# Last tile's third attention in two head groups, part of the rank comparisons on GpSimd, and alpha and step 0's copies moved

## The diff under test

- Start: ScalarE copies tile 0's q2 before it waits for `alpha`, and VectorE copies k1 before it. In step 0 the copies of q1 and v1 out of PSUM are VectorE's, behind its two minimum reductions, where they were ScalarE's. TensorE makes two filler matmuls more between the first two transposes and two more before the first projections.
- Last tile's dl: its scores go to four banks, heads 0 to 3 in `s_even` and `s_odd`, heads 4 to 7 in `o_b` and `m0`; minimum, exp, division, transposes, copies and the weighting by v run by these two head groups. The first minimum stands between the two parts of the first softmax of the router.
- Expert 0's work in that stretch is put in another order: `out0` of tiles 4 to 7 comes behind the indices.
- Ranks: GpSimd makes the comparisons of tiles 4, 5 and 6, the comparison of tile 7 with itself, and those of tiles 4 to 6 with tile 7. VectorE keeps tiles 0 to 3, tile 7 against tiles 0 to 6, and tiles 0 to 3 against tile 7. The ties of GpSimd's tiles take two instructions in place of one.

```diff
+        PAIRED, TURNED = 2 * (NT - 1), NT - 1
+        S_PAIR, O_PAIR = ((s_even, s_odd), (o_b, m0)), (s_even, s_odd)
+        LAST_DVE = 4
+        ahead_pool_s, tie_s = sems("ahead_pool_s tie_s")
...
@@ -250,7 +256,7 @@
         HID0 = ([(c, 0, 4, b) for c, b in enumerate((m1, s_even, s_odd, o_b))]
-                + [(c, 4, NT - 1, b) for c, b in enumerate((m0, s_even, s_odd, m1))]
+                + [(c, 4, NT - 1, b) for c, b in enumerate((m1, o_b, m1, o_b))]
                 + [(c, NT - 1, NT, m1) for c in range(FC)])
...
+            def ranks_before(t, n):
+                w = (t + 1) * P
+                nc.gpsimd.tensor_scalar(ties[:, t, :], prob_row[:, t * P:w], r_prob[:, t:t + 1], None,
+                                        ALU.is_equal).then_inc(tie_s, 1)
+                first = t * P if t == NT - 1 else 0
+                nc.gpsimd.tensor_scalar(ahead[:, t, first:w], prob_row[:, first:w], r_prob[:, t:t + 1], None, ALU.is_lt)
+                if t < NT - 2:
+                    nc.gpsimd.tensor_scalar(ahead[:, t, w:T - P], prob_row[:, w:T - P], r_prob[:, t:t + 1], None,
+                                            ALU.is_le)
+                pool.wait_ge(tie_s, n)
+                nc.gpsimd.tensor_tensor(ties[:, t, :], ties[:, t, :], before[:, :], ALU.mult).then_inc(ahead_pool_s, 1)
+            pool.wait_ge(row_sb, 2)
+            pool.wait_ge(f_prob, 1)
+            ranks_before(5, 1)
             rstd(mv_c, rstd_c, c_mv, c_rstd, NT)
+            ranks_before(6, 2)
+            ranks_before(4, 3)
+            pool.wait_ge(row_sb, 3)
+            pool.wait_ge(f_prob, 2)
+            ranks_before(NT - 1, 4)
+            for t in range(LAST_DVE, NT - 1):
+                nc.gpsimd.tensor_scalar(ahead[:, t, T - P:T], prob_row[:, T - P:T], r_prob[:, t:t + 1], None,
+                                        ALU.is_le).then_inc(ahead_pool_s, 1)
             pool.wait_ge(x3_s, NT)
             nc.gpsimd.tensor_tensor(b20_x[:, NT - 1, :], rows_all[:, NT - 1, D:2 * D], b20_b[:, :], ALU.add).then_inc(b20_x_s, 1)
...
-            act.wait_ge(alpha_in, 16)
-            nc.scalar.activation(alpha[:, 1:2], alpha[:, 0:1], ACT.Exp, scale=-1.0).then_inc(alpha_exp, 1)
...
-                queries(q1[:, :, :], chunks(m1), q1_mm, q1_sb, nA)
-                out_of_psum(v1[:, :, :], by_head(m0), v1_mm, v1_sb, nA)
+                if b:
+                    queries(q1[:, :, :], chunks(m1), q1_mm, q1_sb, nA)
+                    out_of_psum(v1[:, :, :], by_head(m0), v1_mm, v1_sb, nA)
...
             queries(q2[:, :, :], chunks(m0), q2_mm, q2_sb, 1)
+            act.wait_ge(alpha_in, 16)
+            nc.scalar.activation(alpha[:, 1:2], alpha[:, 0:1], ACT.Exp, scale=-1.0).then_inc(alpha_exp, 1)
             step(0, False, False, True)
             step(1, True, False, True)
...
+            def exp_pair(h):
+                act.wait_ge(dl_low, PAIRED + 2 * h + 2)
+                if h == 0:
+                    act.wait_ge(dl_tmm, both(NT - 1))
+                for par in range(2):
+                    for c in range(2 * h, 2 * h + 2):
+                        last = nc.scalar.activation(probs[:, par, c, :], chunks(S_PAIR[h][par])[:, c, :], ACT.Exp,
+                                                    bias=low[:, par, c:c + 1], scale=-1.0,
+                                                    accum_out=wsum[:, par, c:c + 1])
+                last.then_inc(dl_exp, 1)
+            def turned_pair(h):
+                act.wait_ge(dl_tmm, PAIRED + h + 1)
+                nc.scalar.copy(probs_t[:, :, 2 * h:2 * h + 2, :],
+                               chunks(t_bank[h]).rearrange("p (a c) n -> p a c n", a=2)).then_inc(dl_tsb[0], 1)
...
             nc.scalar.activation(r_exp[:, 0:NT - 1, :], r_less[:, 0:NT - 1, :], ACT.Exp).then_inc(f_exp, 1)
-            exp_half(0, dl_low, dl_tmm, NT - 1, dl_exp, NT)
-            exp_half(1, dl_low, dl_tmm, NT - 1, dl_exp, NT)
+            exp_pair(0)
+            exp_pair(1)
+            turned_pair(0)
             hidden0(3)
-            turned(0, dl_tmm, dl_tsb, NT)
+            turned_pair(1)
+            out_of_psum(pair(att_bt, 0), pair(chunks(O_PAIR[0]), 0), ob_mm, ob_sb, NT)
+            out_of_psum(pair(att_bt, 1), pair(chunks(O_PAIR[1]), 1), ob_mm, ob_sb, NT + 1)
             hidden0(4)
-            turned(1, dl_tmm, dl_tsb, NT)
             hidden0(5)
             hidden0(6)
-            out_of_psum(att_bt[:, :, :], chunks(o_b), ob_mm, ob_sb, NT)
-            hidden0(7)
             out_of_psum(ht_all[:, (NT - 1) * P:T], t_even[:, 0:P], ct_mm, ct_sb, NT)
             out_of_psum(lg_all[:, NT - 1, :], t_odd[:, 0:E], cl_mm, cl_s, NT)
             act.wait_ge(f_less, 2)
             nc.scalar.activation(r_exp[:, NT - 1, :], r_less[:, NT - 1, :], ACT.Exp).then_inc(f_exp, 1)
+            hidden0(7)
...
             copy(xc_t[:, :, :], chunks(t_odd)[:, 0:2, :], n_mm, n_sb, 1)
+            copy(k1[:, :, :], chunks(m1), k1_mm, k1_sb, 1)
             dve.wait_ge(alpha_exp, 1)
             V.tensor_scalar(alpha[:, 1:2], alpha[:, 1:2], 1.0, None, ALU.add).then_inc(alpha_s, 1)
             dve.wait_ge(alpha_s, 1)
             V.reciprocal(alpha[:, 2:3], alpha[:, 1:2]).then_inc(alpha_s, 1)
             dve.wait_ge(alpha_s, 2)
             V.tensor_scalar(alpha[:, 3:4], alpha[:, 2:3], -1.0, 1.0, ALU.mult, ALU.add).then_inc(alpha_s, 1)
-            copy(k1[:, :, :], chunks(m1), k1_mm, k1_sb, 1)
...
+                if not b:
+                    dve.wait_ge(q1_mm, nA)
+                    V.tensor_scalar(q1[:, :, :], chunks(m1), -SCALE, None, ALU.mult).then_inc(q1_sb, 1)
+                    copy(v1[:, :, :], by_head(m0), v1_mm, v1_sb, nA)
                 copy(k2[:, :, :], chunks(m1), k2_mm, k2_sb, nA)
                 divide(0, d1_exp, d1_rec, d1_w, nA, alpha[:, 2:3])
...
@@ -802,6 +858,8 @@
                 V.tensor_tensor(r_less[:, t0:t1, :], lg_all[:, t0:t1, :], per_tile(r_max, t0, t1), ALU.subtract).then_inc(f_less, 1)
                 if rank is not None:
                     before_earlier(rank)
+                if low_between is not None:
+                    low_between()
                 dve.wait_ge(f_exp, r)
                 done(V.tensor_reduce(r_sum[:, t0:t1], r_exp[:, t0:t1, :], AX.X, ALU.add))
                 V.reciprocal(r_prob[:, t0:t1], r_sum[:, t0:t1]).then_inc(f_prob, 1)
...
-            probabilities(1, 0, NT - 1)
-            lowest(dl_mm, dl_low, dl_exp, NT - 1, NT)
+            def lowest_pair(h):
+                dve.wait_ge(dl_mm, TURNED + h + 1)
+                if h == 0:
+                    dve.wait_ge(dl_exp, both(NT - 1))
+                for par in range(2):
+                    V.tensor_reduce(low[:, par, 2 * h:2 * h + 2], chunks(S_PAIR[h][par])[:, 2 * h:2 * h + 2, :], AX.X,
+                                    ALU.min).then_inc(dl_low, 1)
+            def divide_pair(h):
+                dve.wait_ge(dl_exp, PAIRED + h + 1)
+                V.reciprocal(rsum[:, :, 2 * h:2 * h + 2], wsum[:, :, 2 * h:2 * h + 2]).then_inc(dl_rec, 1)
+                dve.wait_ge(dl_rec, PAIRED + h + 1)
+                V.tensor_tensor(probs[:, :, 2 * h:2 * h + 2, :], probs[:, :, 2 * h:2 * h + 2, :],
+                                rsum[:, :, 2 * h:2 * h + 2].unsqueeze(3).broadcast_to([P, 2, 2, P]),
+                                ALU.mult).then_inc(dl_w, 1)
+            probabilities(1, 0, NT - 1, low_between=lambda: lowest_pair(0))
+            lowest_pair(1)
+            divide_pair(0)
             copy(prob_row[:, 0:4 * P], o_a[:, :], row_mm, row_sb, 1)
-            divide(0, dl_exp, dl_rec, dl_w, NT, 1.0)
+            divide_pair(1)
             copy(prob_row[:, 4 * P:(NT - 1) * P], m1[:, 0:(NT - 5) * P], row_mm, row_sb, 2)
-            divide(1, dl_exp, dl_rec, dl_w, NT, 1.0)
             choices(1, 0, NT - 1)
             dve.wait_ge(row_sb, 2)
             dve.wait_ge(f_prob, 1)
             ranks_before(0)
             ranks_before(1)
-            ranks_before(2)
             dve.wait_ge(x3_mm, NT)
             dve.wait_ge(xb2_s, NT)
             V.tensor_tensor(rows_all[:, NT - 1, D:2 * D], m0[:, 0:D], xb2[:, :], ALU.add).then_inc(x3_s, 1)
             dve.wait_ge(x3_s, NT)
             stats(rows_all[:, NT - 1, D:2 * D], stat_c, mv_c, c_mv, NT)
+            ranks_before(2)
+            normed(rows_all[:, NT - 1, 0:D], rows_all[:, NT - 1, D:2 * D], mv_c, rstd_c, c_rstd, c_h, NT)
             ranks_before(3)
-            normed(rows_all[:, NT - 1, 0:D], rows_all[:, NT - 1, D:2 * D], mv_c, rstd_c, c_rstd, c_h, NT)
-            ranks_before(4)
-            probabilities(2, NT - 1, NT, rank=5)
-            choices(2, NT - 1, NT, rank=5)
-            ranks_before(6)
+            probabilities(2, NT - 1, NT)
+            choices(2, NT - 1, NT)
+            dve.wait_ge(f_prob, 2)
+            V.tensor_scalar(ahead[:, NT - 1, 0:T - P], prob_row[:, 0:T - P], r_prob[:, NT - 1:NT], None,
+                            ALU.is_lt).then_inc(ahead_s, 1)
             dve.wait_ge(row_sb, 3)
```

(148 more changed lines are left out.)

## What the kernel has to compute

```python
x = x + L0_xattn(layernorm(x), ctx)   # two crossed softmax attentions, 8 heads of 64
                                      # out = out1 * sigmoid(alpha) + out2 * (1 - sigmoid(alpha)), then @ Wout + bout
x = x + L0_ffn(layernorm(x))          # top-1 of 8 gates, capacity by token order, one shared matrix We
x = x + L1_xattn(layernorm(x), ctx)   # softmax(q k^T / 8) v, 8 heads, @ Wo + bo   ("dl" in the kernel)
x = x + L1_ffn(layernorm(x))          # top-1 of 8 experts, relu(h @ W1[e] + b1[e]) @ W2[e] + b2[e]

# routing of L1_ffn: within one expert the tokens are ordered by falling probability
order = lexsort((-top1_prob, top1_idx))
keep  = position_in_group < ceil(T / E * 1.25)     # 160; a token beyond it goes to expert 0
```

## Baseline

| | |
|---|---|
| time, median of 3 runs | 249.36 us (248.93 to 249.87) |
| profiled execution, own time | 250.28 us |
| span of its trace | 248.5 us |
| mean granted TensorE clock | 0.983 of full speed |
| busy TensorE / VectorE / ScalarE / GpSimd | 223.1 / 171.6 / 142.7 / 76.0 us |

### One profiled run, no edit

How to read it: one execution, slowest core, us unless ns; L and a number is a source line. 1 busy time by engine, 2 the same in 40 slices (tenths; PEclk the granted TensorE clock), 3 DMA queues, 4 the chain that set the end, 5 groups by cost and what they waited for, 6 DMA issues and landing times.

```text
span 248.5 us, 5959 instructions
## 1 busy us (share of the span) xinstructions
PE 223.1 (90%) x1990; PEld 179.9 (72%) x1990; DVE 171.6 (69%) x519; ACT 142.7 (57%) x575; POOL 76.0 (31%) x171
## 2 busy tenths in 40 slices
PE   5497896999999999999999999999877998899990
PEld 2474784887797798789779878978754577749980
DVE  2227659778977987897898789789655788613340
ACT  2127537667875765877676577867772753005630
POOL 4001025021512442160244216022414401076453
PEclk9959999999999999999999999999999999999998
DMA  5990002003002100300300040000000000064000
GB/s 134 342 267 0 3 26 82 3 3 106 4 22 70 36 21 0 106 0 21 95 11 21 0 106 0 21 1 3 21 3 0 22 3 22 3 169 108 17 30 26
DMA packets 14096, 11.97 MB, mean 48 GB/s; under 512 B 1461, under 2 KB 11496, under 8 KB 14080
## 3 DMA queue, kind: packets, MB, share of 16 engines
q1 hardware_dynamic: 12960, 9.97, 13.2%
q0 software_dynamic: 752, 1.64, 2.4%
q10 hardware_dynamic: 368, 0.16, 0.3%
HBM read 9.73 MB, written 2.15 MB: 48 GB/s over the span
## 4 chain that ended last, share of the span: by engine, by line
PE 44%; issue 18%; DVE 18%; ACT 7%; POOL 6%; DMA 5%; POOLq 0%; DVEq 0%; ACTq 0%
PE m L940 10%; ACT probs L479 4%; PE s_even L952 4%; PE m L944 4%; PE t_odd L958 4%; PE o_a L976 4%; POOL rstd_b L348 3%; PE t_even L1337 3%; DMA alpha<-_L_xattn_alpha_attn_dram 2%; DVE probs L652 2%; DVE low L640 2%; PE m L987 2%; DMA xg<-rows_dram,g_idx 2%; DVE k L633 2%; DVE h_b L629 1%
## 5 line engine op out<-in xcount | busy, mean ns | idle before, releaser
L479 ACT ACTIVATE probs<-s_even,low 128x128 f32<-128x128 f32 x96 | 34.2, 377 | 8.1 <-DVE low L640 8.1
L479 ACT ACTIVATE probs<-s_odd,low 128x128 f32<-128x128 f32 x96 | 34.7, 402 | 0.0
L940 PE MATMUL m<-xc_t,wk 128*128 128x128 f32 x192 | 27.5, 287 | 0.2
L940 PEld LDWEIGHTS m<-xc_t,wk 128*128 128x128 f32 x192 | 23.8, 194 | 4.5 <-issue 2.5
L944 PE MATMUL m<-wv,xc_t 128*128 128x512 f32 x48 | 25.5, 613 | 0.0
L652 DVE SCALAR_TENSOR_TENSOR probs<-probs,alpha,rsum 128x512 f32<-128x512 f32 x32 | 24.3, 760 | 1.1
L952 PE MATMUL s_even<-k,q 64*128 64x128 f32 x128 | 19.3, 293 | 6.2 <-DVE k L633 3.2
L479 ACT ACTIVATION_READ_ACCUMULATOR probs<-s_odd,low 128x1 f32 x96 | 23.1, 241 | 0.0
L952 PEld LDWEIGHTS s_even<-k,q 64*128 64x128 f32 x128 | 16.2, 196 | 9.3 <-issue 5.1
L479 ACT ACTIVATION_READ_ACCUMULATOR probs<-s_even,low 128x1 f32 x96 | 20.6, 215 | 0.0
L940 PE MATMUL m<-xc_t,wq 128*128 128x128 f32 x128 | 19.1, 295 | 0.3 <-DVE xc_t L633 0.3
(11 more groups left out here) (258 smaller groups left out, 543.8 us busy)
## 6 DMA issues: line engine op xcount, KB each, us to landing
w<-in_L_ffn_W_dram SPq DMA_DIRECT2D x16, 256.0 KB, 3.0
rows_dram<-rows_all SPq DMA_DIRECT2D x8, 128.0 KB, 1.7
wq<-in_L_xattn_Wq_dram SPq DMA_DIRECT2D x3, 256.0 KB, 5.3
wk<-in_L_xattn_Wk_dram SPq DMA_DIRECT2D x3, 256.0 KB, 6.0
wv<-in_L_xattn_Wv_dram SPq DMA_DIRECT2D x3, 256.0 KB, 6.5
x_in<-in_x_dram SPq DMA_DIRECT2D x8, 64.0 KB, 1.8
out_dram<-acc SPq DMA_DIRECT2D x2, 256.0 KB, 2.4
ctx_in<-in_ctx_dram SPq DMA_DIRECT2D x7, 64.0 KB, 2.0
```

Source lines behind the costliest of these rows:

```text
L479: last = nc.scalar.activation(probs[:, par, c, :], chunks(s_bank[par])[:, c, :], ACT.Exp, bias=low[:, par, c:c + 1], scale=-1.0, accum_out ...
L940: last = mm(chunks(bank)[:, c, :], w[:, c * P:(c + 1) * P], src, start=True, stop=True)
```

## On the chip

New time over old: 1.009, so slower.

The changed kernel takes 251.94 us (median of 13 runs, 250.14 to 252.46); the kernel before took 249.87 us beside it (13 runs, 247.82 to 251.27). The ratio is 1.009, with a 95% interval of 1.0063 to 1.0117: slower by 0.9%, where 3% faster was forecast. The profiled execution took 251.42 us, its span is 249.7 us (248.5 before) and the mean granted TensorE clock 0.964 (0.983 before).

The account below looks back on a forecast made before the run. Chains of dependent work at the start and end, not TensorE's load, were taken to set the pace. 249.36 - 4.7 (start) - 2.6 (end) = 242.1 us, range 239.5 to 245.5.

Parts of the forecast that it names:

- The price of a GpSimd comparison: Ranks at the end: GpSimd's roughly 4,200 columns of comparisons should take 7 us and fit.
- the way to be wrong: GpSimd's comparisons at 3.3 ns a column take 14 us, delay last tile and ranks 5 us: 250.4 us; slower 0.03.
- Sign and size of the ranks: Behind the last residual sum, VectorE loses three tiles of ranks, some 1.6 us of which delayed the end; 0.4 off.
- Contention: Ranks at the end: GpSimd and VectorE slow each other; 0.4 us taken off the gain.
- The start: Step 0: earlier k1 copy and first exp gain 4.7 us net, carried through since every later step hangs on it.
- The mechanism: Start: k1 copied at about 8.4 us, first exp near 12.2 instead of 18.04, some 5.8 us earlier.
- The term given back: Start: 1.1 us of the earlier first exp lost to the load of tile 1's rows and a low TensorE clock.
- The head groups: Last tile: exps about 0.6 us sooner, expert 0's work out from between; residual sum about 1.4 us earlier.

## Looking back

### Why the prediction was wrong

The main cause: the comparisons given to GpSimd hold up the ranks by 4.3 us, more than the start gained. GpSimd's last comparison ended 13.24 us behind the last tile's residual sum, where VectorE alone had needed 8.96 us before. With all comparisons back on VectorE, and everything else of the change kept, the kernel took 245.93 us (ratio to before 0.9887, interval 0.9829 to 0.9944); with GpSimd's comparisons alone on the kernel before it took 253.56 us (1.0183, 1.0101 to 1.0266). The complete change took 251.94 us (1.009).

- **The price of a GpSimd comparison** is the step that failed. The prediction took it from GpSimd's copy of 512 columns in 0.61 us and came to 7 us for some 4,200 columns (512 of them are the multiplications of the ties). The copy's rate alone makes 5.0 us of them; how the rest was reckoned it does not say. The traces show 0.60 us for 128 columns and 1.88 us for 640 with VectorE idle, so (1.88 - 0.60) / 512 = 2.5 ns a column, and 2.40 us for 640 beside a busy VectorE. All of GpSimd's rank instructions in the changed kernel add up to 15.9 us. The prediction had named this as the way to be wrong (14 us, held up by 5 us, 250.4 us in all), though it gave all outcomes but "faster" 6% together, while a row of additions at 3.3 ns a column spoke for it. Only the route differed: the last tile was not held up, since the comparisons ahead of its `rstd_c` (GpSimd's small step of the last layer norm) ended at 200.00 us, before VectorE's statistics let `rstd_c` start at 201.27. The queue behind it cost the time. A copy is the wrong row for a comparison.
- **Sign and size of the ranks:** 1.2 us of gain (1.6 for the tiles taken from VectorE, 0.4 off for contention) was forecast, 4.3 us of loss measured. VectorE did get free, its last comparison ended at 208.40 us, but nothing could use it: it then stood idle for 5.53 us. Its relief was small besides: it ended 8.10 us behind the sum instead of 8.96, so beside this work of GpSimd's it had gained 0.9 us. One more GpSimd comparison of 2.25 us in the changed kernel put its last comparison off by 2.29 us and the time up to 254.17 us, by 2.2 us, so GpSimd's queue was the path.
- **Contention** of the two engines was allowed 0.4 us and was mis-sized too. Where VectorE kept all its comparisons and GpSimd made three tiles' worth that nobody read, the kernel took 250.65 us instead of 245.93. In the profiled executions, whose spans are 6.3 us apart (250.4 and 244.1), 2.8 us are VectorE's instructions stretched, 2.6 us came behind the indices, where expert 0's matmuls ran at a low clock, and 0.9 us the start had lost. In the changed kernel the same stretching (1.15 us instead of 0.41 for 384 columns) fell into time in which the ranks waited for GpSimd anyway.
- **The start:** 4.7 us forecast, 3.6 us in the trace of the changed kernel, at the first `rstd_b` (GpSimd's small step of the layer norm behind tile 0's first attention). The mechanism was right, step 0's first exp came 6.6 us earlier (5.8 forecast); up to 1.25 us of that may be scatter, since a trace of another kernel with the old start has this exp at 16.79 instead of 18.04 us. The term given back was mis-sized: not 1.1 but 3.0 us, since VectorE waits until 17.90 us for the rows of tile 1 and TensorE's clock was 0.50 from 20 to 22 us behind that wait. Put in alone, the start gave 1.6 us (247.81 us, ratio 0.993, 0.989 to 0.997), and its trace shows the clock at 0.50 for 6 us, from 20 to 26. The late rows do it without the clock too: in a trace whose clock stayed at 1.00 VectorE waited until 18.51 us for them and the mark came at 30.52, where with rows at 17.64 it had come at 29.66.
- **The head groups:** 1.4 us forecast, nothing found at the last tile's residual sum (the changed kernel was 3.59 us ahead at the end of step 0's work, 3.56 us at the sum). The last tile's first exp did come 0.65 us sooner than the start explains, but TensorE then had nothing to do until the first division, its clock fell to 0.51 between 194 and 196 us, and four transposes took 1.06 us instead of 0.66. With filler matmuls in the gap, and all comparisons on VectorE, the clock held at 1.00 there and the sum came 0.8 us sooner, counted from the first `rstd_b`; a fall of the clock some 8 us later took it back (247.35 us). What the groups are worth with the clock held throughout stays open.

The Trainium skill, in "GPSIMD Engine Reference", section 4.1, calls one-input elementwise work on GpSimd "roughly line-rate"; for these comparisons, of a row with one column, the trace does not agree: 2.5 ns a column, where VectorE took 0.74 us for 1024 columns, 0.7 ns each. The Trainium skill says in "SBUF — State Buffer", section "SBUF: two separate sides", that GpSimd and a VectorE instruction in a two-port performance mode, or with two SBUF inputs where GpSimd's instruction reads SBUF, lock each other out of a shared pair of ports for a whole instruction. No run shows in which mode VectorE's comparisons ran. The stretched instructions (0.41 to 1.15 us for 384 columns) agree in kind. Two rows do not fit a lock for the whole instruction: that stretched one ended at 204.28 us, 1.3 us before the GpSimd comparison beside it (202.91 to 205.60), and VectorE's 768 columns took 0.61 us, as before, in the middle of a GpSimd instruction of 2.48 us. Both rest on the profile's GpSimd spans, which are rough.

### What to carry to other kernels

Price work that is moved to another engine by a row of the same operation on that engine, and where there is none, by the dearest row at hand, not by a copy. Ask of moved work not only whether it fits in the idle time as a sum, but when each piece can start and who waits for the last one: here GpSimd could start most of it only behind the last tile's `rstd_c`, which left it 12 us of queue before the one sum that everything waits for. What tile 5's comparisons alone would give, which it had finished before `rstd_c`, was not run. A gain at the start is measured at the first mark behind it that every later step hangs on; the next load and TensorE's clock may take half of it back. One trace of each kernel is not enough for it: this mark moved by 1.25 us between two traces of the same start.

### What the runs showed of the hardware

- A GpSimd comparison (f32 row against a column, bf16 out) took 0.60 us for 128 columns, 0.92 for 256 and 1.88 for 640 with VectorE idle, three points of one line of 2.5 ns a column. Beside a busy VectorE 128 columns took up to 0.98 us, 256 took 1.35, 640 took 2.25 to 2.40 and 896 took 2.69 to 2.75. VectorE's comparison of 768 columns took up to 1.34 us instead of 0.61 beside it: each can slow the other, but not in every pair of instructions.
- TensorE's clock falls at different places in different runs of nearly the same program: around the last tile's attention it was 0.51 from 194 to 196 us in the changed kernel and 0.50 from 190 to 194 us in the one with all comparisons on VectorE. The kernel before alone took 247.3 us at a mean granted clock of 0.993 and 250.9 us at 0.967. Single traces that differ by 1 or 2 us in a stage can therefore not be told apart without the clock of that stage beside them.
